# Loading a loop's window registers once per turn instead of once per step, in a graph kernel's edge-moving stage

## The chip, the cores and the metric

The kernel runs on one core of a Trainium2 chip. The metric is device time in microseconds of one execution. The kernel before takes 10222.4 us (median of 3 runs, 10221.11 to 10224.18).

## The reference, cut to what matters

Two graph layers over 12,500 nodes with 64 features and 400,000 edges, sorted by their second end `dst`. The change lies in the first layer:

```python
def _L0_gnn_ref(x, edge_index, edge_weight, W, b):     # edge_index = [src, dst]
    row = jnp.concatenate([edge_index[0], loop])
    col = jnp.concatenate([edge_index[1], loop])
    ...
    norm_w = dinv[row] * w * dinv[col]
    agg = jax.ops.segment_sum(norm_w[:, None] * x[col], row, num_segments=N)
    return agg @ W.T + b
```

For each edge the row of `x` at `dst` is read, weighted, and added to the sum of node `src`. The second layer gathers rows of both ends for each edge, puts them through a small network, and sums per `dst`.

## The kernel before, in words

Nodes are cut into `NW` = 98 windows of 128. Edges are cut into `NG` = 625 groups of 640 (`G` = 5 tiles of 128). Since `dst` is sorted and `src` is not, the kernel first moves the weighted rows into an order by `src` in DRAM (`moved`), and then reads them back in `NQ` = 1125 blocks of 640 rows, each of which belongs to one window, and sums them. Both are done by `move_and_sum` (lines 766 to 994), in five chunks (`KC` = 5). Pass c of six moves chunk c and sums chunk c-1, so pass 0 only moves and pass 5 only sums.

A pass is `TURNS` = 25 turns: the first is written out (its sums stand behind its moves), the other 24 are a hardware loop. A turn has `MOVES` = 5 groups to move and `SUMS` = 9 blocks to sum, taken in the order move 0, sums 0 and 1, settle 0, move 1, sums 2 and 3, settle 1, and so on; the last group has one sum, number 8. `over_turns` gives this order to SyncE, VectorE, TensorE and ScalarE alike. GpSimd has its own loop over groups.

One group is moved in these steps:

- VectorE makes `dst_hot` (L855), a 0/1 matrix that picks nodes of one window, and `place_hot` (L865). Where the edges of a group touch further windows, it makes an extra matrix for each (L861).
- TensorE multiplies `dst_hot` with the table of node rows (L922, 15 matmuls into `ps_rows`), closes with L934, and counts places with L938 and L939 into `ps_place`.
- ScalarE weights the rows (L963, five activations) and adds a column (L964).
- VectorE settles: it reduces `ps_place` (L873) and casts the places to integers (L879).
- GpSimd issues five indirect DMAs that scatter the rows to DRAM (L989).

One block is summed so: SyncE reads it back (L839), ScalarE makes three fifths of `lane_hot` (L972, three times, and L978), VectorE makes the rest (L896), and the low halves of the rows (L898, L902). TensorE does 15 matmuls (L951). VectorE adds the sum of the block six back (`LAG` = 6) into `acc` at its window (`keep`, L888). `lane_hot` has three slots, so the makers can run at most that far ahead of TensorE.

Which window a group or a block belongs to is known on the chip only. So the engines load it into registers: `step_tab` has one packed word per group (first and last extra window, and the least window), `q_tab` one word per block. VectorE and TensorE load a group's word at the head of its move (`load_windows`, L1000, and a copy and fields of it, L1003), and VectorE loads a block's word just ahead of `keep` (`window_of`, L848, and the copy L849):

```python
            def window_of(q, t):
                dve.load(q_regs[t:t + 1], q_tab[0:1, bass.ds(q, 1)])
                return dve.snap(q_regs[t]).with_bounds(min_val=0, max_val=NW - 1)
```

Each engine runs its program in order. Loads of registers, register arithmetic, waits and branches are done by the engine's sequencer, which stands ahead of a queue of instructions that the engine works off.

The second layer's loop over groups (`messages`, with `load_blocks` at L1277 and L1278) loads the registers of a turn of four groups at its head: two loads of 6 registers on VectorE and SyncE. At the end of that stage two rounds load 3 registers each. The change leaves this stage as it is.

Of the kernel before, what the change touches and what calls it, by code (L numbers as in the profile page):

```python
# [37 lines left out]
KC = 5  # L38
# [703 lines left out]
            split_bf16(dve, then, y, rest, [parts[:, :, k, :] for k in range(3)], done)  # L742


def over_turns(eng, move, add, settle=None):


    for c in range(KC + 1):
        def turn(i, apart):
            for k in range(MOVES):  # L750
                if c < KC:
                    move(i + c * TURNS, k)
                if c and not apart:
                    for t in range(2 * k, min(2 * k + 2, SUMS)):
                        add(i + (c - 1) * TURNS, t)
                if c < KC and settle:
                    settle(i + c * TURNS, k)
            if c and apart:
                for t in range(SUMS):
                    add(i + (c - 1) * TURNS, t)  # L760
        turn(0, True)
        with eng.Fori(1, TURNS) as i:
            turn(i, False)


def move_and_sum(nc, dst, lane_row, node_id, before_bf, ones_bf, ones, src_hi, src_lo, weight,
# [8 lines left out]
    with ExitStack() as ctx:  # L775
# [45 lines left out]

        @block.sync
        def _(sp):
            def move(turn, k):
                g = turn * MOVES + k

                wait(sp, placed, g - (MOVES - 1))
                sp.dma_start(dst_rows[:, k, :], dst[bass.ds(g * GE, GE)].unsqueeze(0).to_broadcast([P, GE])).then_inc(rows_in[k], 16)
                sp.dma_start(base_rows[:, k, :], tile_base[:, bass.ds(g * (G * NW), G * NW)]).then_inc(rows_in[k], 16)

            def add(turn, t):
                q = turn * SUMS + t
                if isinstance(turn, int) and t == 0:

                    for k in range(MOVES):
                        sp.wait_ge(scattered[k], 16 * G * (turn + TURNS))

                wait(sp, summed, q - (SUMS - 1))
                sp.dma_start(back[:, t, :], moved[bass.ds(q * GE, GE), :].rearrange("(p r) c -> p (r c)", p=P)).then_inc(back_in[t], 16)  # L839
            over_turns(sp, move, add)  # L840

        @block.vector
        def _(dve):
            win_regs = [dve.alloc_register(f"move_dve{i}") for i in range(MOVES)]
            q_regs = [dve.alloc_register(f"sum_dve{i}") for i in range(SUMS)]

            def window_of(q, t):
                dve.load(q_regs[t:t + 1], q_tab[0:1, bass.ds(q, 1)])  # L848
                return dve.snap(q_regs[t]).with_bounds(min_val=0, max_val=NW - 1)  # L849

            def move(turn, k):
                g = turn * MOVES + k
                windows = load_windows(dve, step_tab, win_regs[k:k + 1], g)[0]
                dve.wait_ge(rows_in[k], turn * 32 + 32)
                dve.tensor_scalar(dst_hot[:, 0, :], dst_rows[:, k, :], cols(node_id, windows[2], 1), None,  # L855
                                  ALU.is_equal).then_inc(hot_made, 1)

                def extra(x, win):

                    dve.wait_ge(extra_done, x + 1)  # L860
                    dve.tensor_scalar(dst_hot[:, 1, :], dst_rows[:, k, :], cols(node_id, win, 1), None,  # L861
                                      ALU.is_equal).then_inc(extra_made, 1)
                extra_windows(dve, windows, extra)

                dve.tensor_tensor(hi_hot[:, :, :], lane_row[:, 0:NW].unsqueeze(1).to_broadcast([P, G, NW]),  # L865
                                  cols(src_hi, g * G, G).unsqueeze(2).to_broadcast([P, G, NW]), ALU.is_equal).then_inc(hi_made, 1)

            def settle(turn, k):
                g = turn * MOVES + k
                dve.wait_ge(placed, g + 1)  # L870
                wait(dve, cast, g)
                for j in range(G):
                    last = dve.tensor_tensor_reduce(junk[:, j, :], ps_place[:, j * NW:(j + 1) * NW], hi_hot[:, j, :], 1.0, 0.0,  # L873
                                                    ALU.mult, ALU.add, place_f[:, j:j + 1])
                last.then_inc(read, 1)
                dve.wait_ge(read, g + 1)

                wait(dve, scattered[k], turn * (16 * G))
                dve.tensor_copy(place[:, k, :], place_f[:, :]).then_inc(cast, 1)  # L879
                if isinstance(g, int) and g == 0:  # L880
                    dve.memset(acc, 0.0).then_inc(cleared, 1)
                    dve.wait_ge(cleared, 1)

            def keep(q, t, win):

                wait(dve, added, q)
                here = cols(acc, win * D, D)
                dve.tensor_tensor(here, here, sum_at(t), ALU.add).then_inc(added, 1)  # L888

            def add(turn, t):  # L890
                q = turn * SUMS + t
                s = t % SB
                dve.wait_ge(back_in[t], turn * 16 + 16)

                wait(dve, summed, q - (SB - 1))
                dve.tensor_tensor(hot[:, s, 0:VT, :], lane_row[:, :].unsqueeze(1).to_broadcast([P, VT, P]),  # L896
                                  split3(back[:, t, :], G)[:, 0:VT, D:D + 1].to_broadcast([P, VT, P]), ALU.is_equal)
                dve.tensor_tensor(split3(left[:, s, :], G), split3(back[:, t, :], G)[:, :, 0:D], high_rows(t), ALU.subtract).then_inc(left_made, 1)  # L898
                if not (isinstance(q, int) and q < LAG):
                    keep(q - LAG, (t - LAG) % SUMS, window_of(q, t))  # L900
                dve.wait_ge(left_made, q + 1)
                dve.tensor_tensor(rest[:, s, :], left[:, s, :], high_halves(left[:, s, :]), ALU.subtract).then_inc(lane_made, 1)  # L902
            over_turns(dve, move, add, settle)
            dve.wait_ge(summed, NQ)
            for i in range(LAG):
                keep(NQ - LAG + i, (i - LAG) % SUMS, window_of(NQ + i, i))

        @block.tensor
        def _(pe):
            pe_regs = [pe.alloc_register(f"move_pe{i}") for i in range(MOVES)]  # L910
            pe.sem_inc(extra_done, 1)

            def move(turn, k):
                windows = load_windows(pe, step_tab, pe_regs[k:k + 1], turn * MOVES + k)[0]
                g, h = turn * MOVES + k, k % RB

                wait(pe, rows_ready, g - 1)

                def gather(slot, win, begins):
                    for j in range(G):  # L920
                        for i in range(3):
                            last = pe.matmul(ps_rows[:, h, j * D:(j + 1) * D], dst_hot[:, slot, j * P:(j + 1) * P],  # L922
                                             cols(parts, win * (3 * D) + i * D, D), start=begins and i == j == 0, stop=False, skip_group_check=True)
                    return last

                pe.wait_ge(hot_made, g + 1)
                gather(0, windows[2], True)

                def extra(x, win):
                    pe.wait_ge(extra_made, x + 1)  # L930
                    gather(1, win, False).then_inc(extra_done, 1)
                extra_windows(pe, windows, extra)

                pe.matmul(ps_rows[:, h, G * D:G * D + 1], ones_bf[:, :], ones_bf[:, 0:1], start=False, stop=True, skip_group_check=True).then_inc(gathered, 1)  # L934

                pe.wait_ge(rows_in[k], turn * 32 + 32)
                pe.wait_ge(hi_made, g + 1)
                pe.matmul(ps_place[:, 0:G * NW], ones_bf[0:3, :], base_rows[:, k, :], start=True, stop=False)  # L938
                pe.matmul(ps_place[:, 0:G * NW], before_bf[:, :], hi_hot[:, :, :], start=False, stop=True).then_inc(placed, 1)  # L939

            def add(turn, t):
                q, s = turn * SUMS + t, t % SB
                pe.wait_ge(lane_made, q + 1)
                pe.wait_ge(near_made, q + 1)
# [5 lines left out]
                    for i, piece in enumerate(pieces):  # L950
                        last = pe.matmul(sum_at(t), hot[:, s, j, :], piece, start=(i == j == 0), stop=(i == 2 and j == G - 1))  # L951
                last.then_inc(summed, 1)
            over_turns(pe, move, add)

        @block.scalar
        def _(act):
            def move(turn, k):
                g = turn * MOVES + k
                act.wait_ge(gathered, g + 1)

# [2 lines left out]
                    act.activation(rows[:, k, j, 0:D], ps_rows[:, k % RB, j * D:(j + 1) * D], ACT.Copy, scale=cols(weight, g * G + j, 1))  # L963
                act.activation(rows[:, k, :, D], cols(src_lo, g * G, G), ACT.Copy).then_inc(rows_ready, 1)  # L964

            def add(turn, t):
                q, s = turn * SUMS + t, t % SB
                act.wait_ge(back_in[t], turn * 16 + 16)

# [27 lines left out]
def load_windows(eng, step_tab, regs, g0):  # L997


    eng.load(regs, step_tab[0:1, bass.ds(g0 + 2, len(regs))])  # L1000
    got = []
    for r in regs:
        v = eng.snap(r).with_bounds(min_val=0, max_val=(1 << 30) - 1)  # L1003
        x0 = eng.snap(v & 0xFFFF)
        got.append((x0, eng.snap(x0 + (v >> 23)), window(eng.snap((v >> 16) & 127))))
    return got
# [708 lines left out]
```

## Time and profile before

| what | value |
|---|---|
| median of 3 runs | 10222.4 us |
| the profiled execution | 10222.4 us, with a span of 10220.6 us from first to last instruction |
| `move_and_sum`, first to last of its work | from 1276 us to 5831 us of the span |
| TensorE busy over the span | 7473.4 us (73%) |
| GpSimd busy over the span | 6260.8 us (61%) |
| VectorE busy over the span | 5947.0 us (58%) |
| ScalarE busy over the span | 3955.1 us (39%) |

Times are counted from the span's start. PE is TensorE's matmuls, PEld its weight loads, DVE is VectorE, ACT ScalarE, POOL GpSimd, SP SyncE. A small q behind an engine means its sequencer. Sequencer instructions are not counted as busy: a register load shows as idle time of the engine, if the engine has run dry by then.

### The profile page before, as it was taken

How to read it: one execution, taken by the hardware profiler on the slowest of the kernel's cores; microseconds unless marked ns; L12 is line 12 of the kernel's file. 1: busy time of each engine (PE TensorE's matmuls, PEld its weight loads, DVE VectorE, ACT ScalarE, POOL GpSimd, SP SyncE). 2: the span in 40 equal slices, each digit the busy share in tenths (PEclk: the TensorE clock that was granted, in tenths of full speed). 3: DMA queues.
4: the chain of work that ended last, by engine and by line, in shares of the span. 5: the costliest groups of instructions: out<-in, count | busy, mean ns of one | idle time of the engine just before them, and what ended most of it. 6: DMA issues, size and time to landing. Idle time of an engine off the chain costs nothing. (4 is left out here: it accounts for less than half of the span.)

```text
span 10220.6 us, 257581 instructions
## 1 busy us (share of the span) xinstructions
PE 7473.4 (73%) x65650; PEld 6114.1 (60%) x65651; DVE 5947.0 (58%) x20529; ACT 3955.1 (39%) x13004; POOL 6260.8 (61%) x6304
## 2 busy tenths in 40 slices
PE   4999533356656666666665669999999999999996
PEld 4888411134444444444444558888888888888885
DVE  5888643367767767676777864444444444444444
ACT  4888421155555555555557821111111111111111
POOL 0000077777777777777773047777777777777773
PEclk9999755555555555555555555555555555555556
DMA  5940132244444444444454343333333333333332
GB/s 224 380 192 0 20 86 78 77 117 120 120 117 119 119 117 118 118 114 118 116 116 102 100 114 86 86 86 86 86 86 86 86 86 86 86 86 86 86 86 57
DMA packets 706640, 1085.12 MB, mean 106 GB/s; under 512 B 212289, under 2 KB 448148, under 8 KB 706295
## 3 DMA queue, kind: packets, MB, share of 16 engines
q1 hardware_dynamic: 506548, 774.81, 27.8%
q0 software_dynamic: 200000, 309.20, 11.0%
q8 instruction: 44, 0.72, 0.0%
q14 instruction: 48, 0.39, 0.0%
HBM read 757.38 MB, written 325.98 MB: 106 GB/s over the span
## 5 line engine op out<-in xcount | busy, mean ns | idle before, releaser
L989 POOL DMA_INDIRECT moved<-tables,place x3125 | 3129.3, 1001 | 2196.4 <-issue 2053.6
L1357 POOL DMA_INDIRECT tables<-a_half,src_i x3125 | 3082.7, 986 | 1466.9 <-issue 951.9
L951 PE MATMUL ps_moved<-tables,lane_hot 128*128 128x64 bf16 x11250 | 1029.9, 239 | 1353.1 <-ACT lane_hot L978 1128.8
L951 PEld LDWEIGHTS ps_moved<-tables,lane_hot 128*128 128x128 bf16 x11250 | 871.8, 126 | 1667.3 <-issue 1511.0
L1458 ACT ACTIVATE src_cols<-src_cols 128x640 f32<-128x640 f32 x625 | 460.5, 737 | 3518.5 <-DVE src_cols L1382 3518.5
L1382 DVE TENSOR_TENSOR src_cols<-ps_pre,tables 128x640 f32<-128x640 f32 x625 | 515.3, 824 | 1828.2 <-DMA tables<-a_half,src_i 1828.2
L963 ACT ACTIVATE tables<-ps_rows,edge_cols 128x64 f32<-128x64 f32 x3125 | 709.7, 319 | 2183.2 <-PE ps_rows L934 1567.4
L1477 PE MATMUL ps_msum<-tables,src_cols 128*128 128x64 f32 x6250 | 1497.9, 427 | 0.0
L1477 PEld LDWEIGHTS ps_msum<-tables,src_cols 128*128 128x128 f32 x6250 | 1380.4, 329 | 136.7 <-issue 136.7
L922 PE MATMUL ps_rows<-tables,dst_hot 128*128 x10830 | 809.9, 240 | 733.0 <-DVE dst_hot L855 660.6
L922 PEld LDWEIGHTS ps_rows<-tables,dst_hot 128*128 128x128 bf16 x10830 | 667.9, 125 | 921.8 <-issue 877.2
L873 DVE CUSTOM_DVE_ANT_0 junk<-ps_place,place_hot 128x98 f32<-128x98 f32 x3125 | 610.5, 255 | 878.9 <-PE ps_place L939 877.8
L1505 PE MATMUL ps_pre<-b_rows,tables 64*128 64x128 bf16 x9375 | 1110.0, 309 | 0.0
L972 ACT ACTIVATE tables<-lane_row,tables 128x128 bf16<-128x128 bf16 x3375 | 1105.4, 400 | 11.2 <-DMA tables<-moved 11.2
L1505 PEld LDWEIGHTS ps_pre<-b_rows,tables 64*128 64x128 bf16 x9375 | 945.0, 142 | 122.8 <-issue 122.8
L951 PE MATMUL ps_moved<-rows_rest,lane_hot 128*128 128x64 bf16 x5625 | 992.0, 242 | 0.0
L1475 PE MATMUL ps_msum<-tables,ones 128*1 128x64 f32 x6250 | 765.7, 307 | 252.8 <-ACT src_cols L1458 251.6
L677 PE MATMUL ps_degrees<-tables,lo_hot 128*128 128x128 f32 x6250 | 856.6, 284 | 89.2 <-ACT tables L646 89.2
L646 ACT ACTIVATE tables<-hi_hot,edge_cols 128x98 f32<-128x98 bf16 x3125 | 851.2, 362 | 99.0 <-DVE hi_hot L575 71.2
L677 PEld LDWEIGHTS ps_degrees<-tables,lo_hot 128*128 128x128 f32 x6250 | 749.9, 192 | 102.4 <-ACT tables L646 102.4
L1367 DVE TENSOR_SCALAR tables<-lane_row,base_col,edge_cols 128x64 f32<-128x64 bf16 x3125 | 770.4, 330 | 21.4 <-issue 1.8
L1475 PEld LDWEIGHTS ps_msum<-tables,ones 128*1 128x1 f32 x6250 | 603.4, 117 | 287.2 <-issue 286.4
(224 smaller groups left out, 9645.0 us busy)
## 6 DMA issues: line engine op xcount, KB each, us to landing
tables<-in_dst SPq DMA_DIRECT2D x625, 320.0 KB
tables<-moved SPq DMA_DIRECT2D x1125, 162.5 KB
moved<-sums SPq DMA_DIRECT2D x281, 650.0 KB, 5.9
m_dst_rows<-in_dst SPq DMA_DIRECT2D x625, 160.0 KB
moved<-tables,place POOLq DMA_INDIRECT x3125
tables<-a_half,src_i POOLq DMA_INDIRECT x3125
b_rows<-b_half SPq DMA_DIRECT2D x625, 48.0 KB
base_rows<-tile_bases SPq DMA_DIRECT2D x625, 2.9 KB
```

What stands on the lines that cost most here:

```text
L646: last = act.activation(hi_weight[:, s, j, 0:NW], hi_hot[:, s, j, :], ACT.Copy, scale=cols(weight, g * G + j, 1))
L677: last = pe.matmul(ps[:, 0:P], lo_hot[:, s, j, :], hi_weight[:, s, j, :], start=first and j == 0, stop=last_one and j == G - 1, skip_group ...
L922: last = pe.matmul(ps_rows[:, h, j * D:(j + 1) * D], dst_hot[:, slot, j * P:(j + 1) * P], cols(parts, win * (3 * D) + i * D, D), start=beg ...
L951: last = pe.matmul(sum_at(t), hot[:, s, j, :], piece, start=(i == j == 0), stop=(i == 2 and j == G - 1))
L963: act.activation(rows[:, k, j, 0:D], ps_rows[:, k % RB, j * D:(j + 1) * D], ACT.Copy, scale=cols(weight, g * G + j, 1))
L972: last = act.activation(away[:, s, j - VT, :], lane_row[:, :], ACT.Abs, bias=back[:, t, j * ROW + D:j * ROW + D + 1], scale=-1.0)
L989: pool.indirect_dma_start(out=moved[:, :], out_offset=bass.IndirectOffsetOnAxis(ap=place[:, k, j:j + 1], axis=0), in_=rows[:, k, j, :], in ...
L1357: pool.indirect_dma_start(out=a_rows[:, s, j, :], out_offset=None, in_=a_dram[:, :], in_offset=bass.IndirectOffsetOnAxis(ap=src_i[:, s, j: ...
L1367: last = dve.tensor_scalar(node_hot[:, slot, j, :], lane_row[:, 0:C], start, cols(dst_f, g * G + j, 1), ALU.add, ALU.is_equal)
L1475: pe.matmul(ps_sum[0:1, slot, C:2 * C], ones[:, 0:1], node_hot[:, slot, j, :], start=(j == 0), stop=(j == G - 1))
L1477: last = pe.matmul(ps_sum[:, slot, 0:C], hidden[:, h if slot == 2 else slot, j, :], node_hot[:, slot, j, :], start=(j == 0), stop=(j == G ...
L1505: last = pe.matmul(ps_pre[:, h, j * HD:(j + 1) * HD], dst_hot[:, slot, j * P:(j + 1) * P], b_rows[:, b_slot, i * HD:(i + 1) * HD], start=F ...
```

## The change

In `move_and_sum`, VectorE and TensorE load the registers of a turn at the turn's head. `over_turns` takes a function `load` and hands what it returns to `move` and `add`. TensorE loads the five words of the turn's groups with one instruction. VectorE does that too, and then loads `SUMS + LAG` = 15 words of `q_tab` with one instruction, of which the turn uses the first nine. After the last turn VectorE loads the six words that are left with one instruction. The registers' copies and fields are made at the turn's head too. SyncE, ScalarE and GpSimd do what they did.

```diff
-def over_turns(eng, move, add, settle=None):
+def over_turns(eng, move, add, settle=None, load=None):
     for c in range(KC + 1):
         def turn(i, apart):
+            loaded = load(c, i) if load else None
             for k in range(MOVES):
                 if c < KC:
-                    move(i + c * TURNS, k)
+                    move(i + c * TURNS, k, loaded)
                 if c and not apart:
                     for t in range(2 * k, min(2 * k + 2, SUMS)):
-                        add(i + (c - 1) * TURNS, t)
+                        add(i + (c - 1) * TURNS, t, loaded)
...
         def _(dve):
             win_regs = [dve.alloc_register(f"move_dve{i}") for i in range(MOVES)]
-            q_regs = [dve.alloc_register(f"sum_dve{i}") for i in range(SUMS)]
-
-            def window_of(q, t):
-                dve.load(q_regs[t:t + 1], q_tab[0:1, bass.ds(q, 1)])
-                return dve.snap(q_regs[t]).with_bounds(min_val=0, max_val=NW - 1)
-
-            def move(turn, k):
+            q_regs = [dve.alloc_register(f"sum_dve{i}") for i in range(SUMS + LAG)]
+
+            def load(c, i):
+                windows, wins = None, None
+                if c < KC:
+                    windows = load_windows(dve, step_tab, win_regs, (i + c * TURNS) * MOVES)
+                if c:
+                    dve.load(q_regs, q_tab[0:1, bass.ds((i + (c - 1) * TURNS) * SUMS, SUMS + LAG)])
+                    wins = [dve.snap(r).with_bounds(min_val=0, max_val=NW - 1) for r in q_regs]
+                return windows, wins
+
+            def move(turn, k, loaded):
+                windows = loaded[0][k]
                 g = turn * MOVES + k
-                windows = load_windows(dve, step_tab, win_regs[k:k + 1], g)[0]
...
-                    keep(q - LAG, (t - LAG) % SUMS, window_of(q, t))
+                    keep(q - LAG, (t - LAG) % SUMS, loaded[1][t])
...
-            over_turns(dve, move, add, settle)
+            over_turns(dve, move, add, settle, load)
+            dve.load(q_regs[0:LAG], q_tab[0:1, bass.ds(NQ, LAG)])
             dve.wait_ge(summed, NQ)
             for i in range(LAG):
-                keep(NQ - LAG + i, (i - LAG) % SUMS, window_of(NQ + i, i))
+                keep(NQ - LAG + i, (i - LAG) % SUMS, dve.snap(q_regs[i]).with_bounds(min_val=0, max_val=NW - 1))
...
         def _(pe):
...
-            def move(turn, k):
-                windows = load_windows(pe, step_tab, pe_regs[k:k + 1], turn * MOVES + k)[0]
+            def load(c, i):
+                return load_windows(pe, step_tab, pe_regs, (i + c * TURNS) * MOVES) if c < KC else None
+
+            def move(turn, k, loaded):
+                windows = loaded[k]
...
-            over_turns(pe, move, add)
+            over_turns(pe, move, add, load=load)
```

## Rows read from the trace of the kernel before

**Rows 1.** By pass: us, busy PE, PEld, DVE, ACT, POOL (x), granted clock, DMA share, GB/s.
```profile
1285.00:2095.00 810.00, 284.89 (x2382) 156.29 (x2382) 316.12 (x1681) 157.94 (x768) 614.17 (x626) 0.50 0.29 77
2095.00:2920.00 825.00, 493.20 (x5718) 339.22 (x5718) 580.32 (x2480) 484.29 (x1632) 629.85 (x625) 0.50 0.49 121
2920.00:3766.00 846.00, 512.88 (x5928) 353.55 (x5929) 593.14 (x2547) 487.88 (x1650) 628.73 (x626) 0.50 0.48 118
3766.00:4620.00 854.00, 519.50 (x6040) 359.77 (x6040) 595.59 (x2553) 487.88 (x1650) 628.07 (x627) 0.50 0.48 117
4620.00:5480.00 860.00, 522.45 (x6126) 364.63 (x6123) 595.96 (x2545) 486.62 (x1644) 628.26 (x625) 0.50 0.48 114
5480.00:5830.00 350.00, 216.79 (x3375) 186.18 (x3375) 306.50 (x903) 335.67 (x900) 0.26 (x1) 0.50 0.41 107
```

**Rows 2.** Groups by line, passes 2 to 4: busy, mean ns, idle before.
```profile
L989 POOL DMA_INDIRECT moved<-tables,place x1876 | 1885.8, 1005 | 675.2 <-issue 557.6 <-DVE place L879 117.6
L951 PE MATMUL ps_moved<-tables,lane_hot 128*128 128x64 bf16 x6750 | 620.0, 239 | 904.9 <-ACT lane_hot L978 752.2 <-issue 142.2 <-DVE rows_rest L902 10.4
L963 ACT ACTIVATE tables<-ps_rows,edge_cols 128x64 f32<-128x64 f32 x1870 | 424.7, 319 | 1071.8 <-PE ps_rows L934 1059.5 <-issue 12.2
L922 PE MATMUL ps_rows<-tables,dst_hot 128*128 x6840 | 508.6, 240 | 97.5 <-DVE dst_hot L855 47.8 <-issue 26.2
L855 DVE TENSOR_SCALAR dst_hot<-tables,node_id 128x640 bf16<-128x640 int32 x374 | 208.4, 557 | 267.0 <-issue 267.0
```

**Rows 3.** Sequencer instructions by line: ns min/median/max, first and last start.
```profile
L1000 DVEq TENSOR_LOAD <-step_tab x625: 300/308/549, 1276.3 to 5466.6; - x157
L1000 PEldq TENSOR_LOAD <-step_tab x625: 296/302/492, 1276.5 to 5469.2; - x157
L848 DVEq TENSOR_LOAD <-q_tab x1125: 297/305/364, 2105.9 to 5830.9; - x188
L1277 DVEq TENSOR_LOAD <-rel_tab x158: 762/815/843, 5993.6 to 10025.9; - x158
L1278 DVEq TENSOR_LOAD <-rel_tab x158: 737/1404/1437, 5994.5 to 10026.7; - x158
L1283 DVEq FUSED_REGOPS  x157: 95/226/226, 6041.5 to 10027.5; - x157
L849 DVEq MOVE  x644: 36/36/43, 2107.8 to 5831.3; - x161
```

**Rows 4.** Timeline around a turn's head in pass 2 (head at 3489.2).
```profile
3490.44 0.55 DVE L855 TENSOR_SCALAR dst_hot<-tables,node_id 128x640 bf16<-128x640 int32 x1 [1.12 <-issue]
3491.57 1.13 PE L922 MATMUL ps_rows<-tables,dst_hot 128*128 x15 [0.50 <-issue]
3492.92 1.14 ACT L963 ACTIVATE tables<-ps_rows,edge_cols 128x64 f32<-128x64 f32 x5 [2.96 <-PE ps_rows L934]
3496.04 0.55 DVE L855 TENSOR_SCALAR dst_hot<-tables,node_id 128x640 bf16<-128x640 int32 x1 [0.64 <-issue]
3496.57 0.61 ACT L978 ACTIVATE lane_hot<-tables,ones 128x384 bf16<-128x384 bf16 x1
3497.33 0.27 PE L951 MATMUL ps_moved<-tables,lane_hot 128*128 128x64 bf16 x2 [0.45 <-ACT lane_hot L978]
3498.35 0.97 PEld L922 LDWEIGHTS ps_rows<-tables,dst_hot 128*128 128x128 bf16 x15 [0.22 <-issue]
3499.63 0.52 ACT L963 ACTIVATE tables<-ps_rows,edge_cols 128x64 f32<-128x64 f32 x2 [2.44 <-PE ps_rows L934]
```

**Rows 5.** Timeline of VectorE around a turn's head in pass 5 (head at 5632.6).
```profile
5632.51 0.48 DVE L902 TENSOR_TENSOR rows_rest<-tables 128x320 bf16<-128x320 f32 x1
5633.10 0.43 DVE L896 TENSOR_TENSOR lane_hot<-lane_row,tables 128x256 bf16<-128x256 bf16 x1
```

**Rows 6.** Timeline of VectorE: two block sums back to back in pass 2.
```profile
3491.59 0.42 DVE L896 TENSOR_TENSOR lane_hot<-lane_row,tables 128x256 bf16<-128x256 bf16 x1
3492.86 0.42 DVE L896 TENSOR_TENSOR lane_hot<-lane_row,tables 128x256 bf16<-128x256 bf16 x1
```

## What the change was predicted to do

> **What bounds the kernel now.** I first cut the span by the passes of `move_and_sum` [rows 1], since only this stage is touched. The reader is to see that passes 1 to 4 take 825, 846, 854 and 860 us, each with the same 625 scatters, and that no engine fills any of them; pass 5 takes 350 us with ACT busy for 336.
>
> The groups by line come next [rows 2]. A scatter costs POOL 1.005 us and about 0.3 us of its own issue time (557.6 us over 1876), so five cost 6.55 us and a pass of 125 groups 819 us. Pass 1 is at this floor, and pass 0 lies below it, with fewer things in its way; passes 2 to 4 lie 27, 35 and 41 us above it. There POOL waits for DVE's cast, and the two long waits are PE for ACT's `lane_hot` and ACT for PE's `ps_rows`: PE and ACT wait for each other in turn. So I read one turn in the timeline [rows 4]. In the middle of a turn, ACT's L963 starts at 3492.92 and again at 3499.63. In the 6.71 us between lie ACT's rows and two halves of `lane_hot` (up to 3497.18), then PE's second block (3497.33), then PE's gather L922 (3498.35), then ACT again. That ring is full. It is closed by PE doing gather k+1 only behind the sums of k. VectorE stands beside the ring: the `dst_hot` that starts at 3496.04 is done at 3496.59 and is used at 3498.35, 1.76 us later. VectorE has slack here.
>
> At the turn's head it is otherwise. There the group before had one block to sum and not two, so PE comes early. VectorE is idle for 1.12 us (not 0.64) before L855, its tile is done at 3490.99, and the gather starts at 3491.57. Of these 0.58 us, 0.15 is what PE takes after a release (L978 ends at 3497.18, L951 starts at 3497.33), and the rest PE's own register work. I take the slack at the head as 0.15 us, between 0 and 0.3. So a stall of VectorE at the head goes straight into the ring.
>
> **The price of a load.** A load of one register takes 0.305 us on VectorE and 0.302 on PE [rows 3]. For more registers in one instruction the trace has `load_blocks`, which the change doesn't touch: 6 registers took 0.815 at the median from row 0 of the table and 1.404 from row 1, and the shortest, which are the rounds of 3 registers, 0.762 and 0.737. The points 0.305, 0.737 and 1.404 lie on a line of 0.22 us a register. Six from row 0 are cheaper, 0.10 us a register over one. The two rows differ in how their first word lies in memory (row 0 from a multiple of four words, row 1, which begins 627 words on, from an odd one). The new loads start at 5 words x turn + 2 and 9 words x turn and have odd lengths, as the rounds of 3 have, which never were cheap. So I take 0.22: five registers 1.19 us, fifteen 3.38. The low end, by 0.10, is 0.71 and 1.73.
>
> The Trainium skill (Runtime: NRT & Kernel Launch, Instruction fetch mechanics) says that register loads cost about 200 ns a register even in bulk. By that 15 registers would be 3.1 us and the sum below some 40 us less; the rows' 0.22 is used.
>
> **VectorE's part.** Removed: five loads from the moves and nine ahead of `keep`, per turn. The nine were hidden: two blocks back to back start 1.27 us apart [rows 6], which is the engine's own work, L896, L898, L888 and L902 overlapping, with the load under it. Four of the five show as idle time before L855, but in the middle of a turn, where L855 has 1.76 us of slack. Both give nothing, and would be worth up to 0.3 us a group only if VectorE became the bound there. The fifth is at the head.
>
> Added at the head: one load of 5 (1.19 in place of 0.305), an address operation (0.057 by my estimate from the MOVE's 0.036 and its neighbours), one load of 15 (3.38), and the copies. In the second layer the copies were fused, 0.226 us for all [rows 3]; I take 0.2 more than now. If each were a MOVE of its own with a pause as long (0.07), 19 more would be 1.3. Sum: 0.88 + 0.06 + 3.38 + 0.2 = 4.5 us more (low: 0.41 + 0.06 + 1.73 + 0.1 = 2.3; high: 0.88 + 0.06 + 3.38 + 1.3 = 5.6). The cast of the group before is issued already, and nothing is left in VectorE's queue, so nothing covers this. Behind it are queued `dst_hot`, `place_hot`, two blocks and the settle of group 0; PE waits for the first, then ACT for PE, then POOL for both. No wait is added, and nothing is moved past a DMA of SP or POOL. Less 0.15 of slack, the ring is held 4.35 us (2.0 to 5.6).
>
> **TensorE's part.** In the middle of a turn the gather's first weight load comes after 0.22 us of idle "issue" time [rows 4], and back-to-back weight loads overlap by some 0.07 (0.13 long, 15 in 0.97). So 0.30 us lies between the sums' last matmul and the gather for PE's register work. The load taken away is 0.302 plus its address and copy, more than that. PE is in the ring, so this is a gain: 0.30 us (0.2 to 0.4) x 4 groups = 1.2 us a turn (0.8 to 1.6). At the head PE's load of 5 (1.19) lies beside VectorE's 4.5 and costs nothing; without that cover it would cost 0.9.
>
> **The sum.** Per loop turn +4.35 - 1.2 = +3.15 us, in 24 turns of each of passes 1 to 4: 96 x 3.15 = +302. POOL can't hide it: that passes 2 to 4 lie above its floor shows that its lead from pass 0 is used up by the end of pass 1 already. The four first turns have their moves ahead of their sums and end in a wait for the scatters, which covers about half: 4 x 2.2 = +9 (0 to 18). In pass 0 VectorE's load of 5 (+1.1 us a turn) is hidden, since POOL is the bound (614 busy and 625 x 0.3 of issue in 810).
>
> In pass 5 ACT sets 350 / 25, or 13.7 us a loop turn with nine blocks of 1.52. VectorE's own is 9 x 1.27 = 11.4 and at the head it waits already: 5632.51 to 5633.10 [rows 5] is 0.19 more than the 0.40 between such starts elsewhere. With 3.38 + 0.06 + 0.2 more the turn is 11.4 + 0.2 + 3.64 = 15.3 us, so VectorE becomes the bound: +1.55 x 24 = +37 (0 at the low price, where 13.5 stays under 13.7; 54 at the high). The last load of 6 registers is +-1.
>
> Together +302 + 9 + 37 = +348, or with roundings 350. The profiled execution took 10222.4 us, 1.8 more than its span, and is the median itself: 10222.4 + 350 = 10572 us. Low end: 96 x (2.0 - 1.6) = +38, 10260. High end: 96 x (5.6 - 0.8) + 18 + 54 = +533, 10755.
>
> **The rivals.**
> - *Cheap long loads*: 0.10 us a register. For it: 6 registers in 0.815. Against it: the 3-register rounds, and 1.404 on the other row. The head stalls 2.3: 96 x (2.3 - 0.15 - 1.2) = +91, with some 4 for the first turns 10317 us. Chance 0.18 for 10245 to 10450.
> - *A load of several registers costs 0.815 whatever its length*, which 0.762 for three beside 0.815 for six speaks for and 1.404 against. Head: -0.305 + 2 x 0.815 + 0.26 = 1.6; 96 x (1.6 - 0.15 - 1.2) = +22, near no change: 10244 us. Chance 0.05. The Trainium skill (DMA: Bandwidth & Descriptors, Latency and other measured facts) gives a register load a floor of about 600 ns and says that compilers batch to spread it; by that flat price the change would come out 19 us faster, about no change. The trace disagrees with the floor: one register takes 0.305.
> - *Faster*: the head's stall costs nothing, since the gather at the head is held by PE and ACT and not by `dst_hot`. It decides where the slack at the head is above the stall less 1.2 us, 3.3 by my price. For it: PE's own gap at the head is named "issue" in the row. Against it: the 0.58 us between tile and gather. Then only PE's gain is left: 96 x -1.2 = -115, capped by POOL's floor of 819 us a pass at -109: 10113 us. With it goes a load at 0.305 whatever its length: head 0.56, 96 x (0.56 - 0.15 - 1.2) = -76, 10146 us. Chance 0.08 together.
> - *The long load is split into single ones.* L1277 is one instruction a turn, so no; it would give 20 x 0.34 at the head, some +460, 10680, inside the forecast's own range.
>
> **How the numbers follow.** A measurement of this kernel tells 0.2% (20 us) from no change. Forecast, 10450 to 10760: 0.68; cheap loads 0.18; flat 0.05; faster 0.08; above 10760 0.01. Faster 0.08, within 0.2% 0.05, slower 0.87. The range 10300 to 10760 leaves out less than 2 in 10.
>
> **What would show it.** One TENSOR_LOAD of `q_tab` a turn, near 3.4 us, and 1.2 us for `step_tab`. Idle before L855 near 5.6 us at heads and 0.1 to 0.2 elsewhere. PE's idle time ahead of L922 for `dst_hot`, now 47.8 us in three passes [rows 2], up to some 300. Passes 1 to 4 each 70 to 90 us longer, pass 5 by 37, all else unchanged. POOL waits once a turn for L879. The forecast is wrong if the long load takes under 2 us, if PE's gap before L922 stays, or if the passes grow by less than the stall.

## The result, and the profile after

The changed kernel takes 10471.6 us (median of 4 runs, 10469.4 to 10474.7) against 10222.4: the ratio is 1.0244, 95% interval 1.0226 to 1.0262, so it is 249 us slower. The forecast was 10572 us, 350 us slower. The profiled execution took 10466.7 us, 244 more than that of before.

The passes of the changed kernel, in the columns of [rows 1] (pass 0, passes 1 to 4, pass 5):

```profile
1285.00:2095.00 810.00, 284.07 (x2382) 156.29 (x2382) 315.64 (x1674) 157.93 (x768) 615.11 (x624) 0.50 0.30 77
2096.00:2974.00 878.00, 457.89 (x5718) 326.54 (x5718) 578.86 (x2478) 484.32 (x1632) 627.98 (x626) 0.50 0.47 114
2975.00:3878.00 903.00, 475.56 (x5925) 339.36 (x5925) 593.63 (x2542) 487.84 (x1650) 624.13 (x625) 0.50 0.45 110
3879.00:4788.00 909.00, 480.06 (x6030) 343.86 (x6030) 597.03 (x2551) 487.85 (x1650) 625.40 (x625) 0.51 0.45 110
4789.00:5702.00 913.00, 484.35 (x6132) 349.60 (x6132) 595.46 (x2546) 486.63 (x1644) 622.90 (x625) 0.51 0.44 107
5702.00:6078.00 376.00, 220.58 (x3375) 185.55 (x3375) 288.85 (x903) 335.64 (x900) 0.39 (x1) 0.50 0.39 100
```

Pass 0 is as it was, within 2 us. Passes 1 to 4 are each 53 to 59 us longer (forecast: 70 to 90), pass 5 by 25 to 26. No engine has notably more work: the busy times stay within 2%, or fall (PE's by 7 to 8% in passes 1 to 4). The time is idle time, and the groups by line of passes 2 to 4 say whose (columns of [rows 2]; L999 was L989, L961 was L951, L973 was L963, L932 was L922, L861 was L855; of the releasers L885 was L879, L894 was L888, L944 was L934, L988 was L978):

```profile
L999 POOL DMA_INDIRECT moved<-tables,place x1875 | 1872.9, 999 | 856.2 <-issue 518.7 <-DVE place L885 337.5
L961 PE MATMUL ps_moved<-tables,lane_hot 128*128 128x64 bf16 x6750 | 611.6, 238 | 914.5 <-ACT lane_hot L988 720.0 <-issue 143.7 <-DVE sums L894 37.6
L973 ACT ACTIVATE tables<-ps_rows,edge_cols 128x64 f32<-128x64 f32 x1870 | 424.7, 319 | 1238.4 <-PE ps_rows L944 1232.1 <-issue 6.3
L932 PE MATMUL ps_rows<-tables,dst_hot 128*128 x6840 | 458.1, 241 | 369.4 <-DVE dst_hot L861 369.4
L861 DVE TENSOR_SCALAR dst_hot<-tables,node_id 128x640 bf16<-128x640 int32 x373 | 211.1, 566 | 429.8 <-issue 407.5
```

PE's idle time ahead of the gather on `dst_hot` went from 47.8 to 369.4 us, VectorE's own ahead of that tile from 267.0 to 429.8, nearly all "issue" (407.5): VectorE waits for nothing that the profile shows, and its engine has run dry. The sequencer's instructions (columns of [rows 3]; L1010 was L1000, L853 was L848) say with what its sequencer is busy meanwhile:

```profile
L1010 DVEq TENSOR_LOAD <-step_tab x125: 589/1195/1434, 1275.9 to 5658.9; - x125
L1010 PEldq TENSOR_LOAD <-step_tab x125: 589/1242/1427, 1276.1 to 5660.3; - x125
L853 DVEq TENSOR_LOAD <-q_tab x125: 1543/3437/3554, 2067.3 to 6062.1; - x125
L854 DVEq FUSED_REGOPS  x125: 101/220/220, 2068.8 to 6063.7; - x125
```

The load of 15 words takes 3.44 us at the median, the load of 5 words 1.20, the copies 0.22 in one fused instruction. But the shortest are 1.54 and 0.59: one turn in four is cheap. The timeline of one turn's head in pass 2 (its load of 15 took 3.44) and of group 1 behind it, to lay beside [rows 4]:

```profile
3334.01 0.55 DVE L861 TENSOR_SCALAR dst_hot<-tables,node_id 128x640 bf16<-128x640 int32 x1 [6.02 <-issue]
3334.90 1.13 PE L932 MATMUL ps_rows<-tables,dst_hot 128*128 x15 [5.20 <-DVE dst_hot L861]
3336.26 1.14 ACT L973 ACTIVATE tables<-ps_rows,edge_cols 128x64 f32<-128x64 f32 x5 [7.66 <-PE ps_rows L944]
3338.79 0.17 DVE L885 CAST place<-place_f 128x5 int32<-128x5 f32 x1
3339.09 0.55 DVE L861 TENSOR_SCALAR dst_hot<-tables,node_id 128x640 bf16<-128x640 int32 x1
3341.39 0.88 PEld L932 LDWEIGHTS ps_rows<-tables,dst_hot 128*128 128x128 bf16 x15
3342.57 1.14 ACT L973 ACTIVATE tables<-ps_rows,edge_cols 128x64 f32<-128x64 f32 x5 [2.05 <-PE ps_rows L944]
```

At the head VectorE idles 6.02 us, PE 5.20 for its tile, ACT 7.66 for PE. In the middle of the turn ACT's L973 comes 6.31 us after the one before (6.71 in [rows 4]); the gather has no idle time ahead of its first weight load (0.22 there), and its 15 loads take 0.88 us (0.97 there).

In pass 5, beside [rows 5], the block sums of VectorE around a head (L902 was L896):

```profile
5791.44 0.41 DVE L902 TENSOR_TENSOR lane_hot<-lane_row,tables 128x256 bf16<-128x256 bf16 x1
5796.63 0.42 DVE L902 TENSOR_TENSOR lane_hot<-lane_row,tables 128x256 bf16<-128x256 bf16 x1 [3.85 <-issue]
5797.91 0.42 DVE L902 TENSOR_TENSOR lane_hot<-lane_row,tables 128x256 bf16<-128x256 bf16 x1
```

Behind 3.85 us of idle time they follow each other 1.28 us apart, as the 1.27 in [rows 6] with a load under each; three turns in four take 15.4 us, the fourth 13.5 (before: 13.7 each).

### The profile page after: what moved, and what is told of

Its sections match the earlier page's. It is cut to its first block and busy times, and to the rows that moved or that the text cites. A ratio compares the mean times of both kernels' runs of the same rounds, so it can differ in the third digit from the quotient of the medians.

```text
span 10464.9 us, 252582 instructions
## 1 busy us (share of the span) xinstructions
PE 7337.2 (70%) x65650; PEld 6063.6 (58%) x65651; DVE 5917.6 (57%) x20529; ACT 3955.1 (38%) x13004; POOL 6244.1 (60%) x6304
## 5 line engine op out<-in xcount | busy, mean ns | idle before, releaser
L999 POOL DMA_INDIRECT moved<-tables,place x3125 | 3116.7, 997 | 2432.0 <-issue 2009.8
L961 PE MATMUL ps_moved<-tables,lane_hot 128*128 128x64 bf16 x11250 | 1024.8, 239 | 1382.9 <-ACT lane_hot L988 972.9
L961 PEld LDWEIGHTS ps_moved<-tables,lane_hot 128*128 128x128 bf16 x11250 | 867.1, 126 | 1697.5 <-issue 1406.4
L973 ACT ACTIVATE tables<-ps_rows,edge_cols 128x64 f32<-128x64 f32 x3125 | 709.7, 319 | 2405.5 <-PE ps_rows L944 1790.0
L932 PE MATMUL ps_rows<-tables,dst_hot 128*128 x10830 | 742.1, 241 | 1099.7 <-DVE dst_hot L861 1088.7
L932 PEld LDWEIGHTS ps_rows<-tables,dst_hot 128*128 128x128 bf16 x10830 | 644.5, 128 | 1201.8 <-issue 1183.9
L879 DVE CUSTOM_DVE_ANT_0 junk<-ps_place,place_hot 128x98 f32<-128x98 f32 x3125 | 611.0, 255 | 867.5 <-PE ps_place L949 867.5
L961 PE MATMUL ps_moved<-rows_rest,lane_hot 128*128 128x64 bf16 x5625 | 988.9, 241 | 0.0
```

Of the source, the lines that this page charges most:

```text
L999: pool.indirect_dma_start(out=moved[:, :], out_offset=bass.IndirectOffsetOnAxis(ap=place[:, k, j:j + 1], axis=0), in_=rows[:, k, j, :], in ...
```

## The experiments

The figure that all runs are compared by is the mean time from one group's gather to the next (from the end of one L934 to the next, loop turns of passes 1 to 4), apart for group 0, at the head, and for groups 1 to 4. "Passes 1 to 4" runs from the first scatter of pass 1 to the last of pass 4. The ratio is to the kernel before on the same chip: 10222.4 us for the changed kernel, and 10204 to 10208 us on the chips of the experiments.

| kernel | median us | ratio, 95% | passes 1 to 4 | gather, head | gather, others |
|---|---|---|---|---|---|
| before | 10222.4 | | 3385 | 6.41 | 6.99 |
| changed | 10471.6 | 1.0244 (1.0226 to 1.0262) | 3606 | 10.45 | 6.54 |
| e1 TensorE's part alone | 10119.9 | 0.9913 (0.9897 to 0.9930) | 3294 | 7.27 | 6.53 |
| e2 VectorE's part alone | 10636.6 | 1.0418 (1.0401 to 1.0436) | 3781 | 10.42 | 7.00 |
| e3 nine words | 10314.0 | 1.0101 (1.0084 to 1.0118) | 3485 | 9.25 | 6.54 |
| e4 nine words, aligned | 10217.0 | 1.0012 (1.0003 to 1.0022) | 3391 | 8.30 | 6.54 |
| e7 loads in the turn before | 10101.3 | 0.9894 (0.9878 to 0.9911) | 3258 | 6.64 | 6.57 |
| e8 three words, TensorE | 10372.3 | 1.0160 (1.0143 to 1.0177) | 3551 | 6.40 | 7.42 |
| e9 three words, VectorE | 10228.2 | 1.0020 (1.0011 to 1.0030) | 3389 | 6.40 | 6.98 |
| e12 nine words, VectorE | 10338.2 | 1.0131 (1.0114 to 1.0148) | 3510 | 6.36 | 7.24 |

**e1, TensorE's part alone.** The changed kernel, with VectorE's program as before.

```diff
-                windows = loaded[0][k]
                 g = turn * MOVES + k
+                windows = load_windows(dve, step_tab, win_regs[k:k + 1], g)[0]
...
-                    keep(q - LAG, (t - LAG) % SUMS, loaded[1][t])
+                    keep(q - LAG, (t - LAG) % SUMS, window_of(q, t))
...
-            over_turns(dve, move, add, settle, load)
+            over_turns(dve, move, add, settle)
```

> The kernel before with TensorE's part of the change alone: one load of five words at the turn's head, VectorE as before. Theory A (TensorE stands in the ring, and what its loads leave between the sums and the gather is worth more than the 0.30 us that I forecast: the gathers of groups 1 to 4 follow each other 0.45 us faster in the trace of the changed kernel): -1.8 us a turn, less about 1 us for the load of 5 at the head, which nothing covers now, so -0.8 x 96 = about -77 us, 10145 us (10110 to 10180; the floor is about 10113, where GpSimd fills passes 1 to 4). Rival B (the faster gathers come from VectorE's loads being gone from the moves): no gain, or the head's load alone: 10220 to 10310 us.

**e2, VectorE's part alone.** The changed kernel, with TensorE's program as before.

```diff
-                windows = loaded[k]
+                windows = load_windows(pe, step_tab, pe_regs[k:k + 1], turn * MOVES + k)[0]
...
-            over_turns(pe, move, add, load=load)
+            over_turns(pe, move, add)
```

> The kernel before with VectorE's part alone: loads of 5 and 15 words at the head, TensorE as before. Theory A: the head's added stall of 4.3 us goes into the ring, nothing is given back: 4.1 x 96 and 29 for pass 5, about +430 us, 10650 us (10600 to 10690). Rival B (VectorE's lighter moves give the 0.45 us back): +250 us as in the full change, 10440 to 10520 us.

Both came out as theory A has it, e1 at 10120 us, 25 us better than its forecast, and e2 at 10637. Passes 1 to 4 as one stretch, of e1 and of e2:

```profile
2091.00:5385.00 3294.00, 1894.82 (x23805) 1358.50 (x23805) 2395.41 (x10123) 1944.49 (x6576) 2500.96 (x2501) 0.51 0.49 121
```

```profile
2099.00:5880.00 3781.00, 2048.21 (x23805) 1417.23 (x23805) 2359.90 (x10123) 1946.71 (x6576) 2514.29 (x2500) 0.50 0.42 105
```

The faster gathers (6.53) are TensorE's alone, the slow heads (10.42) VectorE's alone. In passes 1 to 4 the parts give -91 and +396 us, 305 in sum, and together they give +221. The missing 84 is TensorE's load at the head: alone it costs 7.27 - 6.41 = 0.86 us a turn, and beside VectorE's stall it costs nothing.

**e3 and e4, what the long load costs.** e3 loads the nine words that are used. e4 loads them from a copy of the table with twelve words a turn, so that each load starts at a multiple of four words.

```diff
-                    dve.load(q_regs, q_tab[0:1, bass.ds((i + (c - 1) * TURNS) * SUMS, SUMS + LAG)])
+                    dve.load(q_regs[0:SUMS], q_tab[0:1, bass.ds((i + (c - 1) * TURNS) * SUMS, SUMS)])
```

```diff
+            sp.dma_start(q_pad[:, :, 0:SUMS], q_tab[:, 0:NQ].rearrange("p (a b) -> p a b", b=SUMS)).then_inc(tables_padded, 16)
...
-                    dve.load(q_regs, q_tab[0:1, bass.ds((i + (c - 1) * TURNS) * SUMS, SUMS + LAG)])
+                    dve.load(q_regs[0:SUMS], q_pad_flat[0:1, bass.ds((i + (c - 1) * TURNS) * 12, SUMS)])
```

> The changed kernel with 9 words of the table loaded per turn and not 15; the six that the turn never uses are left out. Theory A (each word beyond those that come in fours costs 0.22 to 0.25 us): the load takes 2.07 us and, in one turn of four, 0.81, in place of 3.47 and 1.56; on average 1.24 us less a turn. 100 turns of passes 1 to 4: -124 us; pass 5 falls back to ScalarE's 13.7 us a turn: -29. About 10320 us (10290 to 10350). Rival B (a load has a price by itself, the unused words are nearly free): no change from 10472 us.

> The changed kernel, with the nine words of each turn laid out 12 words apart ahead of the first turn, so that every load of the sums' windows starts at a multiple of four words, and with nine words loaded. Theory A (four words at the price of one from a multiple of four on): that load takes 0.85 us in every turn, in place of 3.47 in three turns of four and 1.56 in the fourth (2.99 in the mean), so 2.1 us less a turn: 100 turns of passes 1 to 4 -210, pass 5 at 13.7 us a turn -29, against 10472: 10233 us (10200 to 10260), and 0.9 x 75 + 0.04 x 25 = 70 to 90 below the variant with nine words unaligned. Rival (the memory's place in the table, not the start's alignment, or the extra transfer costs): as with nine words, about 10320.

Both as theory A has it: 10314 and 10217 us. The step from e3 to e4 was 97 us (94 in passes 1 to 4) and not the 70 to 90 expected: three turns in four save 1.24 us, not 0.9. The load, of e3 and of e4:

```profile
L853 DVEq TENSOR_LOAD <-q_tab x125: 834/2084/2204, 2072.2 to 5918.1; - x125
```

```profile
L858 DVEq TENSOR_LOAD <-q_pad x125: 832/842/917, 2068.9 to 5820.0; - x125
```

**e5, the price list.** The kernel before, with 32 loads of 1 to 16 words ahead of the first turn, three times; the register loaded last is used.

```diff
+                dve.load(trial[0:4], q_tab[0:1, 8:12])
+                use(3, r * 32 + 9)
+                dve.load(trial[0:4], q_tab[0:1, 9:13])
+                use(3, r * 32 + 10)
...
             over_turns(dve, move, add, settle)
```

> The kernel before, with 32 loads of registers ahead of the first turn, each three times: 1, 2, 3, 4, 5, 6, 8, 9, 12, 15 and 16 words, starting at word 8, 9 or 10 of the table. Theory A (from a multiple of four words on, four words come at once at the price of one, all others singly): from word 8, 1 word 0.31 us, 3 words 0.76, 4 words 0.31, 5 words 0.60, 8 words 0.6, 9 words 0.8, 12 words 0.8, 15 words 1.56, 16 words 1.1; from words 9 and 10, 0.305 + 0.22 for each further word, 3.4 us for 15. Rival B (pairs of words from an even word on): words 8 and 10 cost alike. Rival C (a flat price beyond a few words): 9, 12, 15 and 16 words cost the same.

Of the sequencer's rows, for 1, 3, 4, 4, 5, 9, 9, 15, 15, 16 and 16 words; the first of each length starts at word 8, the second, where there is one, at word 9:

```profile
L910 DVEq TENSOR_LOAD <-q_tab x3: 316/316/557, 1276.7 to 1372.1; - x3
L922 DVEq TENSOR_LOAD <-q_tab x3: 757/757/757, 1280.4 to 1375.6; - x3
L928 DVEq TENSOR_LOAD <-q_tab x3: 359/365/368, 1283.1 to 1378.3; - x3
L930 DVEq TENSOR_LOAD <-q_tab x3: 957/960/961, 1283.7 to 1378.9; - x3
L934 DVEq TENSOR_LOAD <-q_tab x3: 616/622/628, 1285.9 to 1381.5; - x3
L952 DVEq TENSOR_LOAD <-q_tab x3: 853/853/866, 1298.3 to 1393.9; - x3
L954 DVEq TENSOR_LOAD <-q_tab x3: 2061/2061/2064, 1299.3 to 1394.9; - x3
L964 DVEq TENSOR_LOAD <-q_tab x3: 1543/1549/1562, 1310.5 to 1406.1; - x3
L966 DVEq TENSOR_LOAD <-q_tab x3: 3379/3379/3380, 1312.2 to 1407.8; - x3
L970 DVEq TENSOR_LOAD <-q_tab x3: 1111/1111/1111, 1319.3 to 1414.9; - x3
L972 DVEq TENSOR_LOAD <-q_tab x3: 3603/3603/3603, 1320.6 to 1416.2; - x3
```

From word 8, four words cost 0.365 us, little more than one; from word 9 they cost 0.960. Sixteen cost 1.11 or 3.60. Starts at word 10 cost what starts at 9 do (3.385 for 15), so pairs are not the rule. In the changed kernel the three turns in four whose loads start one, two and three words behind a multiple of four all cost the dear price. From a multiple of four words on, words come in fours, and each of what is left over costs 0.22 to 0.26 us, about what each word of any other load costs. Fifteen from such a start are three fours and three singles, dearer than sixteen. That accounts for every fourth turn: 9 and 5 words times the turn, plus a fixed offset, fall on a multiple of four once in four turns.

**e6 and e7, the loads where the engines wait.** The words of the next turn are loaded at the end of the turn before, after the registers' copies have been made at its head. The `early` place is TensorE's, the other VectorE's, which loads nine words and not fifteen.

```diff
                     move(i + c * TURNS, k, loaded)
+                if fetch and early and k == MOVES - 1:
+                    fetch(c, i + 1)
...
+                if fetch and not early and k == MOVES - 1:
+                    fetch(c, i + 1)
                 if c < KC and settle:
                     settle(i + c * TURNS, k)
```

> The loads of the next turn's words stand at the end of the turn before: on TensorE ahead of the last block's sums, where it waits for ScalarE; on VectorE, nine words and not fifteen, ahead of the last settle, where it waited 2.9 us for TensorE. Only the copies are made at the head. Theory A (the price of the change is where the loads stand, with VectorE's queue dry and the ring waiting): the head's stall goes, TensorE's gain stays, passes 1 to 4 come to GpSimd's floor of some 820 us each, pass 5 to 13.7 us a turn: 10110 to 10140 us, as with TensorE's part alone. Rival (the sum of the sequencer's work matters, wherever it stands): 10300 us as with nine words at the head.

e6 took 10093.5 us, but its result is wrong: by an error of mine its blocks of chunk 0 were added at wrong windows, and it loaded nine words more in each turn of pass 1. Nothing rests on its time.

> As the variant with the loads moved into the turn before, with the one error in it mended: there VectorE loaded the first nine words of the table anew in each turn of pass 1, now only in its first. Theory A (what costs is where the load stands): passes 1 to 4 at GpSimd's floor, 811 to 825 us each, head and other gathers both some 6.5 us apart, pass 5 at 13.7 us a turn: 10095 to 10130 us, below TensorE's part alone by up to 25, since the head's 1.1 us of idle time and TensorE's own load there go too. Rival (the sum of the sequencer's work matters): 10300 us.

e7 takes 10101.3 us: 106 below the kernel before on the same chip, and the lowest of all kernels with a right result. Passes 1 to 4, and the waits of passes 2 to 4 (us in total, times, longest):

```profile
2102.00:5359.00 3257.00, 1894.70 (x23805) 1359.67 (x23805) 2370.53 (x10123) 1945.03 (x6576) 2495.01 (x2500) 0.51 0.49 122
```

```profile
POOL moved L1013 <- issue: 524.8, 1721, 0.3
DVE dst_hot L870 <- issue: 73.3, 75, 1.1
POOL moved L1013 <- DVE place L894: 44.2, 145, 0.3
```

POOL now waits at most 0.3 us at a time: its 2500 scatters of 0.998 us with 0.305 between them make 3257 us, and that is the stretch. GpSimd is the bound, in all four passes (816, 816, 812 and 815 us). Since e7 merges the loads as the changed kernel does, with nine words in place of fifteen, and e3 with nine words at the head takes 10314 us, the place of the loads is worth some 210 us.

**e8, e9, e12, who is on the path in the middle of a turn.** The kernel before, with a longer load in the moves of groups 1 to 4: three words, on TensorE (e8) or VectorE (e9), and nine words on VectorE (e12, which uses the first of them). e8's edit, e9's being the same on VectorE:

```diff
-                windows = load_windows(pe, step_tab, pe_regs[k:k + 1], turn * MOVES + k)[0]
+                windows = load_windows(pe, step_tab, pe_regs[k:k + 1], turn * MOVES + k)[0] if k == 0 else load_last(pe, step_tab, pe_regs[k:k + 3], turn * MOVES + k)
...
+def load_last(eng, step_tab, regs, g):
+    eng.load(regs, step_tab[0:1, bass.ds(g, 3)])
+    return windows_in(eng, regs[2:3])[0]
```

> The kernel before with TensorE loading three words in place of one in the moves of groups 1 to 4 of each turn, of which it uses the last: +0.44 us a load by the measured prices. Theory A (TensorE's load lies in the ring): the gathers of these groups follow 0.44 us later each, 0.44 x 384 = +169 us, 10370 to 10385 us. Rival (TensorE's sequencer has time to spare): no change.

> The same three words in place of one on VectorE, in the moves of groups 1 to 4. Theory A (VectorE stands beside the ring in the middle of a turn, with 1.76 us of slack at its 0/1 matrix): no change, within 10 us. Rival (VectorE's loads in the moves are on the path): +169 us.

> Nine words in place of one on VectorE in the moves of groups 1 to 4: +1.76 us a load, +0.55 where the start is a multiple of four words, +1.46 in the mean. VectorE waits about 1.04 us a group ahead of its settle and 0.1 to 0.3 of what a load leaves open. Theory A (what counts is that idle time of 1.04 us a group, not the 1.76 us at the 0/1 matrix): a stall of 0.3 to 0.5 us a group in 384 groups, +110 to +190 us, 10320 to 10400 us. Rival (the slack of 1.76 us at the matrix covers it all): no change.

e8: +165 us, each gather 0.43 us later, as expected: TensorE's load is in the ring to its full length. e9's gathers did not move, but its total was 21 us up, outside the 10 us expected. So it ran again (e11) beside an unchanged kernel (e10).

> The kernel before, unchanged, to have its trace from the same chip as the two runs beside it. Expected: within 0.1% of the kernel before, moves and sums 4195 us from the first scatter to the last, the second layer's loop 4025 to 4035 us.

> The run with three words in place of one on VectorE once more. It was 21 us above the kernel before, though its own trace has the stage with the change at 4198 us against 4195. Theory A (no cost in this stage; the 21 us lie in the second layer's loop, whose instructions are the same and which differs by up to 20 us between kernels): the stage within 5 us of the unchanged kernel's, the rest of the difference behind it. Rival (each longer load costs 0.05 us): the stage 20 us longer.

e10 took 10204.8 us (ratio 0.9999), e11 10223.1 (1.0018). Counted from the traces, e11's stretch of the scatters is 4200 us against 4190 in e10, and the second layer's loop 4031 against 4024. The 10 us in the stage are neither the 5 of theory A nor the 20 of the rival. In the loop turns of passes 1 to 4 nothing moved (gathers 6.98 and 6.99). Half of the 10 us is in the four first turns, whose moves have no sums between them (their five gathers took 117.0 us in sum against 112.0), and half in pass 0, which took 806 to 809 us in the five traces with VectorE's program as before and 809 to 816 in the nine others. So the loads in the middle of a loop turn cost nothing, and some 8 of the 18 us lie in untouched code, for a reason that stays open.

e12: +134 us, within what theory A has; its gathers are 0.25 us later, less than the 0.3 to 0.5 expected. These make some 97 us, the four first turns 18 (129.7 us against 112.0) and pass 0 8. The waits of passes 2 to 4, e12 first, then e10:

```profile
DVE dst_hot L856 <- issue: 706.0, 374, 2.8
DVE junk L874 <- PE ps_place L940: 130.2, 135, 2.7
```

```profile
DVE junk L873 <- PE ps_place L939: 469.1, 305, 2.9
DVE dst_hot L855 <- issue: 266.2, 373, 1.1
```

The 440 us that the longer loads add ahead of the tile came for the larger part (339) out of the time that VectorE had waited for `ps_place`; the 101 us that this did not cover are about what the stretch grew by (from 2558 to 2649 us).

## Why the prediction was right, and which terms were mis-sized

- **The mechanism held.** The stall at the head goes into the ring of TensorE and ScalarE, the loads in the middle of a turn and ahead of `keep` were hidden on VectorE (e2: the others' gathers stay at 7.00), and TensorE's single loads were on the path (e1, e8). The slack of 1.76 us that the prediction read at the `dst_hot` tile was too large, though: in e12 the loads grew by 1.49 us in the mean and the gathers still came 0.25 us later, since what covers them is VectorE's wait for `ps_place`, 469 us over the 375 groups of three passes in e10, or 1.25 us each. The forecast did not depend on the difference.
- **The number.** Of +350 us +249 came, 71%. Every term of the sum erred towards a longer time; only within the stall did two errors partly cancel.
- **The stall at the head** was forecast at +4.5 us of VectorE's idle time and measured at +4.3 (mean from 1.08 to 5.41 over the loop turns of passes 1 to 4). The ring got +4.04 of it against the forecast 4.35. The dear loads were priced right, 3.38 (3.44 measured) and 1.19 (1.20). Missed was that a turn in four is cheap: the mean load of 15 is 2.99 us and not 3.38. I had read the cheap 6-word load of row 0 and its start at a multiple of four [rows 3], and set it aside because odd lengths seemed never to be cheap; a 3-word load has no four in it, and so could not tell. What surrounds the loads was priced too low, 0.26 us where 4.32 less 2.99 and 0.75 (1.06 - 0.31, the mean load of 5 for one of one word) leaves 0.58; that hid part of the miss, by luck. 96 x -0.31 = -30 us.
- **TensorE's gain**, forecast at 0.30 us a group, was 0.45. This is the term that was furthest off: 96 x 4 x -0.15 = -58 us. The starts of the gather's weight loads show where it comes from: counted from the start of the last sum's, the first four came at 0.377, 0.502, 0.638 and 0.653 us in the mean of these groups, and now come at 0.053, 0.107, 0.160 and 0.213. So 0.32 us is the first one's. Another 0.15 was lost on the second and third, of which the fourth gave back 0.04. In the gather at 3498.35 of before, the sequencer's address arithmetic (FUSED_REGOPS of L922, 46 ns each) stands ahead of each of the first three weight loads; in the changed kernel's at 3341.39 all three lie ahead of the first. The gap that the profile shows as idle time was here a lower bound of what the load cost.
- **Pass 5**: +29 us by the length of its 24 loop turns, and +25 from the last scatter to the last `keep`, against +37. Three turns in four are 15.4 us, as forecast (15.3), the fourth is 13.5. The forecast's base of 13.7 us a turn is right, but isn't 350 / 25, which is 14.0.
- **The cover** of TensorE's load at the head (0.9 us by the forecast, if bare) was 0.86 in e1. POOL's floor of 819 us a pass is 814 in e7, and the prediction's own row gives that too: 625 x (1.005 + 557.6 / 1876) = 814.
- **The balance**: the 96 heads +387.9 us and the 384 other gathers -174.7; with +7.4 at the first turns and the passes' ends that is +220.6 for passes 1 to 4. Pass 5 adds 25.2 and pass 0 1.9, and work outside the stage, which the change doesn't touch, takes 3.4 away: 244.3, the difference of the two profiled spans.
- **The signs**: the idle time ahead of the tile came as named (5.4 us at heads, 0.09 elsewhere), PE's for `dst_hot` was 369 and not up to 300, and the passes grew by less than the 70 to 90 us named. The long load took under 2 us in one turn of four, which is the part that the price had wrong. The last sign, passes that grow by less than the stall, couldn't decide: the forecast's own 70 to 90 us lie below 24 x 4.5 = 108.
- Of the rivals, the price by a flat rate is refuted by e3 and e5, the covered head by e2, the split into single loads by the one TENSOR_LOAD of `q_tab` a turn (x125), and cheap long loads hold in one turn of four. The Trainium skill (Runtime: NRT & Kernel Launch, Instruction fetch mechanics) has some 200 ns a register even in bulk. That page describes such loads as loads from HBM, while the tables here lie in SBUF; the rows here agree for words from other starts (0.22 each), and not for whole fours from a multiple of four, where three more words cost 0.05 (e5).

## What to carry to other kernels

A register load is work of the sequencer. Where the engine's queue holds work it costs nothing (VectorE's blocks back to back start 1.27 us apart at the median of passes 1 to 4, with a load under each as before or without one as changed), and where the engine waits later anyway it costs nothing up to that wait (e9, e12). With the queue dry, at the head of a loop's turn, everyone behind it waits. Ahead of merging many small loads into one, count the words and look where the engine has run dry; in passes 1 to 4 the merge gave 91 us on TensorE, where the small loads stood in the ring, and cost 396 us on VectorE, where they had been hidden. The better place for both is behind the last use in the turn before (e7), where the engine waits anyway.

## What the runs showed of the hardware that I had not expected

- From a multiple of four words on, four registers load in 0.365 us (one takes 0.31), eight in 0.61, sixteen in 1.11; from any other start each word costs 0.22 us more, sixteen 3.60 (e5). So it pays to pad a table so that loads start at a multiple of four words (e4), and from such a start sixteen words cost less than fifteen (1.11 against 1.55).
- The second layer's loop, whose program is the same in all kernels, took from 4020 us (e12) to 4046 us (e5) in the traces, an unexplained 0.25% of the whole. The kernel before alone took 4035 us in its first trace and 4024 in e10, so not all of that comes from the kernel. Differences of that size need their own trace.
